# A transformer block with conditioning: reordered start, sixth group's statistics, GpSimd order and one wait

## What was changed

In the start-up, two of the twelve opening warm-up matmuls go. `weight_casts` makes one ScalarE operation where it made two (the tile `wlb` goes), and step 3 moves from before unit 0 into unit 0, on ScalarE and on GpSimd. The first sample's scores go to banks 0 to 3, not 4 to 7; the first key chunk of sample 1 stands between its three-head and its fourth-head matmuls. Sample 1's scores are issued ahead of the transpose of sample 0's maxima, which VectorE adds between the first two reductions of sample 1. The gate product moves behind the transposes of group 1, and ScalarE's copies with it; group 1's chunks go key, both, query.

In the units, the sixth group's statistics move from unit 3 to unit 2 on VectorE. GpSimd runs `alt_parts` first in unit 3 as well. The wait for the fourth heads' DMA moves from before all score matmuls of a group to between the three-head and the fourth-head ones.

```diff
         wlr = sb("wlr", [LROWS, WCOLS])
-        wlb = sb("wlb", [LROWS, WCOLS], BF16)
         wlt = sb("wlt", [LROWS, WCOLS], BF16)
...
                 lo, hi = SETS[n]
-                pool.wait_ge(w_cast, 2 * step + 2)
+                pool.wait_ge(w_cast, step + 1)
                 nc.gpsimd.tensor_tensor((wlr, wl)[part][:, lo:hi], wlt[:, lo:hi], (wlf[0:LROWS], wlr)[part][:, lo:hi],
...
             weight_adds(2)
-            weight_adds(3)
             pool.wait_ge(few_in, 16)
...
-                rows_first = u % 2 == 0 and 2 <= u < B - 2
+                rows_first = (u % 2 == 0 or u == 3) and 2 <= u < B - 2
                 if rows_first:
                     alt_parts(u)
+                if u == 0:
+                    weight_adds(3)
                 if u < 4:
...
                     act.wait_ge(w_rest, n + 1)
-                nc.scalar.activation(wlb[:, lo:hi], (wlf[0:LROWS], wlr)[part][:, lo:hi], ACT.Copy).then_inc(w_cast, 1)
-                act.wait_ge(w_cast, 2 * step + 1)
-                nc.scalar.activation(wlt[:, lo:hi], wlb[:, lo:hi], ACT.Copy,
+                nc.scalar.activation(wlt[:, lo:hi], (wlf[0:LROWS], wlr)[part][:, lo:hi], ACT.Copy,
                                      scale=few[0:LROWS, part:part + 1]).then_inc(w_cast, 1)
...
                 if g == 1:
-                    both_copy(g % RING, slice(0, GT), bank(6)[:, 0:GT], False).then_inc(both_copied, 1)
+                    both_copy(g % RING, slice(0, GT), bank(5)[:, 0:GT], False).then_inc(both_copied, 1)
                 else:
...
                 act.wait_ge(q_done, g)
-                nc.scalar.activation(qt[:, g % RING, 0, :], bank(5)[:, 0:GT], ACT.Copy).then_inc(q_copied, 1)
+                nc.scalar.activation(qt[:, g % RING, 0, :], bank(6 if g == 1 else 5)[:, 0:GT], ACT.Copy).then_inc(q_copied, 1)
...
             weight_casts(1)
-            first_copies(1, bank(3)[:, 0:N], bank(0)[:, 0:N])
+            first_copies(1, bank(6)[:, 0:N], bank(7)[:, 0:N])
+            modulate(1, bank(0))
+            act.wait_ge(hlf_zero, 2)
+            left_first(1, bank(0)[0:LEFT, GT:2 * GT])
             act.wait_ge(gates_done, 1)
-            nc.scalar.activation(gate_r[:, :], bank(0)[0:B, N:N + 2 * D], ACT.Copy).then_inc(gates_copied, 1)
-            left_rows_copy(1, bank(0)[0:B, 416:416 + 2 * LEFT])
-            modulate(1, bank(1))
-            act.wait_ge(hlf_zero, 2)
-            left_first(1, bank(2)[0:LEFT, 0:GT])
+            nc.scalar.activation(gate_r[:, :], bank(1)[0:B, 0:2 * D], ACT.Copy).then_inc(gates_copied, 1)
+            left_rows_copy(1, bank(1)[0:B, 416:416 + 2 * LEFT])
             weight_casts(2)
             exponents(0)
+            keys_copy(1)
             queries_copy(1)
-            keys_copy(1)
             modulate(2, bank(1))
             left_copy(2)
-            weight_casts(3)
...
                     modulate(G, bank(1))
+                if u == 0:
+                    weight_casts(3)
                 if u < 4:
...
                 lo, hi = g * GB, (g + 1) * GB
-                if g > 2:
+                if g > 2 and g != 5:
                     sums(g)
...
                                         ALU.subtract, ALU.mult).then_inc((xn_first, xn_ready)[b], 1)
-            sums(1)
             dve.wait_ge(hlf_zero, 2)
...
             for b in range(GB):
+                if b == 1:
+                    sums(1)
                 dve.wait_ge((xt_first, xt_done)[b], 1)
...
-
-            def row_maxima(b, between=None):
-                r = b % 2
+            sums(2)
+
+            def row_maxima(b, behind=(None, None)):
+
+                r, src = b % 2, lower if b == 0 else upper
                 for j in range(2):
...
                     nc.vector.tensor_reduce(nm[:, r, TILE * j + MROW:TILE * j + MROW + 4],
-                                            bank(4 + j).rearrange("p (h m) -> p h m", h=4),
+                                            src[:, j, :].rearrange("p (h m) -> p h m", h=4),
                                             AX.X, ALU.max, negate=True).then_inc(max_ready, 1)
-                if between:
-                    between()
+                    if behind[j]:
+                        behind[j]()
                 dve.wait_ge(p1_done, QUADS * (b + 1))
                 nc.vector.tensor_reduce(nm[:, r, 2 * TILE:4 * TILE].rearrange("p (j w) -> p j w", w=TILE)[:, :, MROW:MROW + 4],
-                                        upper[:, 2:4, :].rearrange("p j (h m) -> p j h m", h=4),
+                                        src[:, 2:4, :].rearrange("p j (h m) -> p j h m", h=4),
                                         AX.X, ALU.max, negate=True).then_inc(max_ready, 1)
...
             dve.wait_ge(ones_set, 6)
-            row_maxima(0, lambda: mask_first(1, bank(2)))
-            sums(2)
-            add_maxima(0)
+            row_maxima(0, (None, lambda: mask_first(1, bank(5))))
             statistics(2)
-            row_maxima(1)
+            row_maxima(1, (lambda: add_maxima(0), None))
             dve.wait_ge(k_done, 1)
...
                                     few[:, 2:2 + PACK, None].to_broadcast([P, PACK, GT]), ALU.mult).then_inc(km1_ready, 1)
+            keys_first(1, slice(0, GT), bank(5)[:, 0:GT])
             add_maxima(1)
-            keys_first(1, slice(0, GT), bank(6)[:, 0:GT])
             dve.wait_ge(slots_set, 1 + VRING)
...
                     row_maxima(u + 2)
-                if u in (1, 3, 5, 6):
+                if u in (1, 5, 6):
                     statistics((u + 7) // 2 if u < 6 else 7)
...
                     normalise(G)
+                if u == 2:
+                    sums(5)
                 if u == B - 1:
...
                     left_over()
+                if u == 2:
+                    statistics(5)
             dve.wait_ge(gates_in[2], 16)
...
             pe.wait_ge(warm_set, 1)
-            keep_warm(12)
+            keep_warm(10)
             pe.wait_ge(silu_ready, 3)
...
             def scores_q(b, fourth=None):
-                g, t = b // GB, tok(b)
+
+                g, t, first = b // GB, tok(b), 0 if b == 0 else 4
                 for j in range(QUADS):
-                    nc.tensor.matmul(bank(4 + j)[:, 0:PACK * N].rearrange("p (a m) -> p a m", a=PACK),
+                    nc.tensor.matmul(bank(first + j)[:, 0:PACK * N].rearrange("p (a m) -> p a m", a=PACK),
                                      qt[rows(j), g % RING, 0, t], km[rows(j), g % RING, :, t], start=True, stop=True)
...
                     fourth()
+                if g >= 2 and b % GB == 0:
+                    pe.wait_ge(fourth_in, 5 * 16 * (g - 1))
                 for j in range(QUADS):
-                    nc.tensor.matmul(bank(4 + j)[:, PACK * N:4 * N], qt[rows(j), g % RING, 1, t],
+                    nc.tensor.matmul(bank(first + j)[:, PACK * N:4 * N], qt[rows(j), g % RING, 1, t],
                                      key_of(g, PACK, j, t), start=True, stop=True).then_inc(p1_done, 1)
...
+
+                first_chunk(1, 2, C_K, bank(5)[:, 0:N], k0_done)
                 pe.wait_ge(both0_copied, 1)
...
             pe.wait_ge(q0_copied, 1)
-            fourth_of_first()
-            scores_q(0)
+            pe.wait_ge(rows_ready, 2)
             pe.wait_ge(ht_ready, GB)
             pe.wait_ge(hlf_ready, GB)
-            pe.wait_ge(rows_ready, 2)
-            first_chunk(1, 2, C_K, bank(2)[:, 0:N], k0_done)
-            first_chunk(1, 2, C_Q, bank(0)[:, 0:N], q0_done)
-            first_chunk(1, 2, C_B, bank(3)[:, 0:N], b0_done)
+            scores_q(0, fourth_of_first)
+            first_chunk(1, 2, C_Q, bank(7)[:, 0:N], q0_done)
+            first_chunk(1, 2, C_B, bank(6)[:, 0:N], b0_done)
+            pe.wait_ge(xn_ready, 2)
+            pe.wait_ge(max_ready, 1)
+            for b in range(GB):
+                nc.tensor.transpose(bank(0)[:, b * N:(b + 1) * N], xn[:, 1, b, 0:P], ident[:, :])
+                mm = nc.tensor.transpose(bank(0)[0:LEFT, GT + b * N:GT + (b + 1) * N], xn[:, 1, b, P:D], ident[:, :])
+            mm.then_inc(xt_done, 1)
             pe.wait_ge(wa_in[1], 16)
+            pe.wait_ge(max_ready, 2)
+            ada_product(bank(1)[0:B, 0:2 * D], 0, 0, False, (slice(None), slice(2, 6, 3), slice(None)))
+            ada_product(bank(1)[0:B, 416:416 + 2 * LEFT], 0, 0, False, (slice(None), slice(3, 5), slice(P, D)))\
+                .then_inc(gates_done, 1)
+            pe.wait_ge(km0_ready, 2)
             pe.wait_ge(q0_copied, 2)
-            ada_product(bank(0)[0:B, N:N + 2 * D], 0, 0, False, (slice(None), slice(2, 6, 3), slice(None)))
-            ada_product(bank(0)[0:B, 416:416 + 2 * LEFT], 0, 0, False, (slice(None), slice(3, 5), slice(P, D)))\
-                .then_inc(gates_done, 1)
-            pe.wait_ge(xn_ready, 2)
-            for b in range(GB):
-                nc.tensor.transpose(bank(1)[:, b * N:(b + 1) * N], xn[:, 1, b, 0:P], ident[:, :])
-            pe.wait_ge(km0_ready, 2)
-            for b in range(GB):
```

(11 more changed lines are left out.)

## The program it belongs to

```python
ada = silu(cond) @ w_ada + b_ada
shift_a, scale_a, gate_a, shift_f, scale_f, gate_f = split(ada, 6)
h = ln(x) * (1 + scale_a) + shift_a
q, k, v = heads(h @ w_qkv + b_qkv)
a = softmax(q @ k.T * 9 ** -0.5) @ v
x = x + gate_a * (a @ w_proj + b_proj)
h = ln(x) * (1 + scale_f) + shift_f
out = x + gate_f * (gelu_tanh(h @ w_fc1 + b_fc1) @ w_fc2 + b_fc2)
```

## The kernel as it stood

| | |
|---|---|
| time of a call, median of 3 runs | 155.5 us (155.27 to 156.29) |
| profiled execution, own time | 156.67 us |
| its span | 154.6 us |
| TensorE busy | 147.0 us (95% of the span) |
| VectorE / ScalarE / GpSimd busy | 97.3 / 92.2 / 85.8 us |
| TensorE's granted clock | 0.998 |
| TensorE busy in 0 to 10, 10 to 15, 15 to 20, 20 to 25 us | 8.79, 3.95, 4.44, 4.58 us |
| TensorE busy in 25 to 30, 45 to 50, 50 to 55, 55 to 60 us | 4.99, 4.55, 4.81, 4.68 us |
| TensorE busy in 60 to 80 and 80 to 100 us | 19.89 and 20.00 us |
| first ScalarE cast of a weight part (256 columns) and its scaled copy | 0.42 and 0.51 us |
| load of the first third of w_ada, issued at 0.72 us | 3.5 us to landing |

### One profiled run, no edit

The page is one execution under the profiler, slowest core; times in us unless marked ns, Lnnn a source line. Parts: engine busy times, 40 slices in busy tenths (PEclk is TensorE's granted clock), DMA queues, the critical chain, the costliest instruction groups (busy, mean ns, idle before and its releaser), DMA issues.

```text
span 154.6 us, 4978 instructions
## 1 busy us (share of the span) xinstructions
PE 147.0 (95%) x1944; PEld 118.3 (77%) x1944; DVE 97.3 (63%) x276; ACT 92.2 (60%) x217; POOL 85.8 (55%) x243
## 2 busy tenths in 40 slices
PE   7979899999998999999999999999999999999992
PEld 2656687787877787788878887876699889888882
DVE  6756979578598698899687888863264443111102
ACT  3067887677978575586486568557943642552240
POOL 7518474554585974583681883647658777422110
PEclk9999999999999999999999999999999999999999
DMA  4977270026020039100100000000000111110111
GB/s 107 222 165 211 61 232 11 17 84 163 24 78 20 19 91 224 26 7 4 26 7 4 24 7 0 6 0 4 0 0 6 38 38 38 38 45 0 38 38 38
DMA packets 12008, 8.35 MB, mean 54 GB/s; under 512 B 1145, under 2 KB 11186, under 8 KB 11986
## 3 DMA queue, kind: packets, MB, share of 16 engines
q1 hardware_dynamic: 11810, 7.86, 19.0%
q10 hardware_dynamic: 176, 0.18, 0.5%
HBM read 6.23 MB, written 1.20 MB: 48 GB/s over the span
## 4 chain that ended last, share of the span: by engine, by line
PE 85%; DVE 5%; issue 3%; DMA 2%; ACT 2%; SPq 2%; DVEq 0%
PE upper L1257 13%; PE lower L946 9%; PE upper L934 9%; PE upper L955 9%; PE lower L1007 6%; PE upper L925 6%; PE upper L1007 5%; PE upper L892 4%; PE upper L962 2%; PE lower L983 2%; DMA k<-kt 2%; PE upper L939 2%; PE lower L899 2%; PE lower L972 2%; PE lower L917 2%
## 5 line engine op out<-in xcount | busy, mean ns | idle before, releaser
L547 ACT ACTIVATE ex<-lower 128x1024 f32<-128x1024 f32 x32 | 31.0, 1021 | 22.3 <-PE lower L946 22.3
L752 DVE TENSOR_REDUCE nm<-upper 128x4 f32<-128x512 f32 x32 | 20.6, 686 | 8.8 <-PE upper L939 8.8
L1257 PE MATMUL upper<-w,hg 128*128 128x144 f32 (+2 forms) x160 | 21.3, 286 | 0.0
L1257 PEld LDWEIGHTS upper<-w,hg 128*128 128x128 f32 (+2 forms) x160 | 20.2, 190 | 0.6
L758 DVE TENSOR_REDUCE nm<-upper 128x8 f32<-128x1024 f32 x16 | 19.4, 1214 | 0.0
L596 ACT ACTIVATE hg<-lower 128x256 f32<-128x256 f32 (+1 forms) x21 | 7.9, 382 | 16.9 <-PE lower L1008 16.7
L955 PE MATMUL upper<-ex,vp 128*32 128x128 f32 x512 | 17.3, 276 | 0.0
L934 PE MATMUL upper<-km,qt 32*128 32x384 f32 x128 | 14.8, 531 | 2.2 <-DVE k L739 1.3
L400 POOL TENSOR_TENSOR km<-kt,few 128x768 f32<-128x768 f32 x6 | 8.8, 1469 | 14.2 <-ACT kt L569 14.2
L946 PE MATMUL lower<-qa,km 32*128 32x128 f32 x384 | 14.5, 277 | 0.7 <-issue 0.6
L860 DVE TENSOR_TENSOR fr<-upper,gates 128x144 f32<-128x144 f32 x16 | 4.7, 305 | 16.3 <-PE upper L1257 16.2
(11 more groups left out here) (165 smaller groups left out, 344.6 us busy)
## 6 DMA issues: line engine op xcount, KB each, us to landing
gates<-gate_d SPq DMA_DIRECT2D x1, 1152.0 KB, 6.9
out_x<-yo SPq DMA_DIRECT2D x7, 144.0 KB, 1.9
gates<-gate_d SPq DMA_DIRECT2D x1, 864.0 KB, 5.7
xs<-in_x SPq DMA_DIRECT2D x4, 144.0 KB, 4.1
xs<-in_x SPq DMA_DIRECT2D x2, 288.0 KB, 3.3
bl<-left_d SPq DMA_DIRECT2D x2, 256.0 KB, 4.0
qt<-kt SPq DMA_DIRECT2D x6, 64.0 KB
k<-kt SPq DMA_DIRECT2D x24, 9.0 KB
```

The costliest lines, as they stand in the source:

```text
L547: nc.scalar.activation(ex[:, b % 2, 2 * i:2 * i + 2, :], lower[:, 2 * i:2 * i + 2, :], ACT.Exp, scale=SCALE).then_inc(ex_ready, 1)
L752: nc.vector.tensor_reduce(nm[:, r, TILE * j + MROW:TILE * j + MROW + 4], bank(4 + j).rearrange("p (h m) -> p h m", h=4), AX.X, ALU.max, ne ...
L1257: mm = nc.tensor.matmul(bank(6 + b)[:, 0:D], hg[0:n, g % 2, c, b * N:(b + 1) * N], w2[0:n, c, :], start=(c == 0), stop=(c == NCH - 1))
```

## Forecast, written ahead of the run

TensorE was taken to bound the units, so early gains reach the end: start-up 1.55 us, less 0.4 us in unit 1, plus 0.9 us in units 3 and 5, makes 2.05 us, so 153.4 us (8 in 10 between 152.3 and 155.0).

## On the chip

Run time went down by 1.4%.

The changed kernel takes 153.34 us (median of 5 executions, 153.12 to 156.48) against 155.5 us (median of 5 beside them, 155.21 to 156.29); the ratio is 0.9857 with a 95% interval of 0.983 to 0.9884. In this comparison and the experiments together, 7 of 43 executions of kernels with ten opening warm-up matmuls took 1.6 to 3.9 us more than their kernel's median, and none of 57 with twelve took even 1.5 us more; the ratios leave out the four slowest of the seven.

The account below looks back on a forecast made before the run.

Parts of the forecast that it names:

- TensorE bounds the units: From 60 to 100 us TensorE is busy 39.9 of 40 us, so a microsecond gained earlier should reach the end.
- Without two of twelve warm-up matmuls: Start-up: two matmuls of 0.44 us less let the modulation and the chain behind it begin 0.85 us earlier.
- The start-up's chain: Maxima, exponent scores and copies followed to unit 0's scores, with the filled first wait and the keys' wait: 0.7 us more.
- the wait of 1.04 us: Start-up: first scores wait 1.04 us for the fourth heads' keys on VectorE; three-head matmuls and a key chunk fill it.
- the 0.30 us wait: Scores of unit 0: a wait of 0.30 us for the keys goes, counted within the chain's 0.7 us.
- Unit 1 gives back 0.4 us: GpSimd's 0.71 us weight add in unit 0 precedes group 3's parts, so TensorE waits some 0.4 us.
- Units 3 and 5 give 0.9 us: Waits in units 3 and 5 shrink through earlier maxima, the fourth heads' DMA and attended rows: 0.9 us in sum.
- the statistics: Units 3 and 5: without the sixth group's statistics ahead, VectorE adds the maxima in time; a 0.45 us wait goes.
- the attended rows: Units 3 and 5: attended rows made first on GpSimd give 0.2 us.
- the wait for the DMA: Units 3 and 5: of the 0.32 us wait for the fourth heads' DMA, about 0.25 us goes.

## Afterwards

### Why the prediction came true, and where its parts were wrong

The prediction was 153.4 us, and the changed kernel took 153.34 us, against 155.5 us before. The main cause of the gain is the reordered start-up. It shows in two kernels that both ran twelve opening warm-up matmuls and whose condition was ready at the same time (6.97 and 6.98 us): the kernel before with only the three items of the units changed reached its first value matmuls at 25.05 us, and the changed kernel with its two warm-ups put back at 23.77 us. That is 1.28 us, of the 2.16 us by which the medians differ. By the distances in the traces the rest is 0.47 us from statistics that VectorE makes a unit earlier, 0.36 us from weight casts in one operation, some 0.3 us from two warm-up matmuls less, and about -0.3 us that units 1 and 11 give back: 1.28 + 0.47 + 0.36 + 0.3 - 0.3 = 2.1 us. The parts are each one trace against another; the median times alone would not separate them.

- TensorE bounds the units, so what is gained early reaches the end: right. Apart from units 1, 3, 4, 5 and 11 the distance from unit to unit is the same within 0.06 us before and after, and the gain at the first values (2.3 us between the two profiled executions) and that of the units (0.9 us) make up the 3.2 us between their spans.
- Without two of twelve warm-up matmuls the condition's products start 0.85 us earlier: wrong in size. With the two put back into the changed kernel the condition came 0.32 us later, and the kernel took 153.56 us instead of 153.34, within the noise; alone in the kernel before, ten instead of twelve gave 155.49 us against 155.61, a ratio of 0.9989 (0.9957 to 1.0021). The step that failed was to take 0.44 us for one from the trace of before. All of its twelve ran at the slower rate; in other executions the rate rises some microseconds earlier, and the last ones take half as long. The 1.33 us by which the condition came earlier in the profile of the changed kernel than in that of the kernel before is mostly this, and not the change. Nor is the 0.3 us a clear gain: only kernels with ten warm-ups had executions 1.6 to 3.9 us over their median (7 of 43, none of 57 with twelve), and in the kernel before, ten gave 155.87 us on average over all executions where twelve gave 155.59 us.
- The start-up's chain gives 0.7 us more: too small, it gave 1.28 us, in three parts.
- Its first part, 0.34 us: from the first key chunk to the first exponents' scores TensorE takes 8.89 us in the kernel before (18.16 - 9.27) and 8.55 us in the changed one (16.51 - 7.96). With all of the first sample's scores waiting for the fourth heads' keys again, but the rest of the new order kept, it takes 9.10 us. So filling the wait of 1.04 us gave 0.55 us, and the rest of the reordering up to there cost 0.21 us. The fill gave only half, since the same matmuls between the first scores and the transposes of group 1 take 2.93 us with the fill and 2.52 us without. The changed order also has a wait of 0.83 us for sample 0's added maxima, the same with the fill and without it.
- Its second part, 0.65 us: from the exponents' scores to the first values it is 7.62 us before and 6.97 us in the changed kernel, and with group 1's chunks in the order key, query, both again it is 7.62 us again, so the new order is worth 0.65 us. In the old one the fourth heads' keys, made by VectorE from the "both" chunk, are what unit 0's scores wait for. I had counted the 0.30 us wait for them that the trace before named. But late keys also hold VectorE's queue: its copy of the values comes behind them, and TensorE's next exponents' scores begin only 0.1 us after that copy's end, 1.27 us behind the scores of unit 0 where it is 0.99 us in the changed kernel.
- Its third part, 0.29 us, I had passed over: VectorE summed group 1 before the first left-over rows, and when the condition comes at 7 us and not at 8, TensorE waits 0.46 us for those rows. With the sums between the two samples' rows the wait is gone (key chunk at 8.25 and not 8.54 us). Together 0.55 - 0.21 + 0.65 + 0.29 = 1.28 us. The sums were not changed by themselves, nor was the weight-cast step that moved out of the start-up.
- Unit 1 gives back 0.4 us, for GpSimd makes a weight add in unit 0: right in kind and, by argument, in cause. TensorE waits 0.27 us there for GpSimd's parts, behind the weight add that moved into unit 0; the unit takes 6.48 and not 6.31 us, so the price is 0.17 us.
- Units 3 and 5 give 0.9 us, 0.45 for the statistics, 0.2 for the attended rows, 0.25 for the wait for the DMA: only the first holds. With all three put back into the changed kernel unit 3 takes 5.86 and not 5.40 us, and neither of the other two waits comes back; the kernel took 153.67 us. The wait of 0.32 us for the DMA was in one execution, and in neither of the two other traces that wait for it at the same place. The attended rows' 0.2 us hid another limit: in unit 4 the kernel before also waited for VectorE's maxima, 0.30 us in the trace that had the attended rows early.
- Left out of the sum: the casts. I had held ScalarE for slack, for it is busy 60% of the span and its waits are long. But a cast stands at the head of a queue of another engine: GpSimd waits for it, makes the weight add, and only then the residual and the rstd that VectorE's normalise waits for, and VectorE adds the maxima behind that. With two operations for each cast the kernel took 153.97 us (ratio to before 0.9889, where the change has 0.9857), TensorE's wait of 0.31 us in unit 4 was back, and the unit took 5.82 and not 5.46 us.

So the mechanism was right in the main, but that 153.4 us was met to 0.1 us is luck: warm-ups 0.5 us too much, DMA and attended rows 0.45 us too much and unit 11's 0.15 us not foreseen, against start-up 0.6 us, casts 0.36 us and unit 1 0.2 us too little. Two things stay open. Unit 11 takes 0.15 us more in four of the six traces of the new start-up, between the fourth-head scores and the exponents' scores, and no wait is listed there. With two casts unit 1 takes another 0.3 us, for ScalarE copies the attended rows that much later, and what delays this copy is not shown.

### What to carry to other kernels

A filled wait is not worth its length, even if no later wait grows: here filling 1.04 us gave 0.55 us, for the matmuls, cut into more pieces, took 0.41 us longer. Judge it by the distance between fixed points and not by the waits that have gone. Among several outputs of one stage, make first the one with the longest tail behind it on other engines; that swap of two chunks gave 0.65 us. And an operation on a slack engine is not free if an in-order queue elsewhere waits for it before doing something urgent; follow the queue behind the wait, not only the data. Last, warm-up matmuls cannot be priced by one trace or by a median: look also at how often an execution is far above it.

### What the hardware showed that I had not expected

TensorE's rate at the start differs from execution to execution of nearly the same code. A warm-up matmul of 128x512 takes 0.43 us at first and half of that later, a ratio of two, as between the clock's levels of 1.2 and 2.4 GHz; yet the granted clock reads 1.00 in every stretch up to 17 us in all nine traces, so the rate has to be read from the durations. The rate rose at about 5 us in the changed kernel, about 7 us in the kernel before, about 10.4 us with the old chunk order and about 16.8 us with ten warm-ups in the kernel before, although TensorE had in all of them done the same ten or twelve warm-ups from 1.04 us on. The two latest rises are both in kernels with ten, behind the condition's narrow products; whether the two missing warm-ups cause them, two traces can't show. That only kernels with ten had executions 1.6 us and more over their median speaks for it.

The Trainium skill (TensorE: Matmul & The Clock Gate, Part 1: The HAM clock gate) says that the number of matmuls run at the low clock varies from run to run of the same kernel. This case's traces agree, with rises between about 4 us (estimated from the length of the warm-ups, 3.92 us for ten where ten slow ones take 4.45 us) and 16.8 us. The same section gives the transition point's variation under sustained matmuls as 500 ns either way, and by that all kernels here would have reached the full rate within about a microsecond of one another. The traces differ by over 12 us, although in the two with the latest rises TensorE shows as busy for all of 5 to 10 us; the measurement decides.
